# Relational rounds of a graph network on one NeuronCore: edges sorted by type, 14 masked products a batch instead of 56, message rows brought back through DRAM

## The chip, the cores and the metric

One NeuronCore of one Trainium2 chip runs the program; there is no traffic with other cores. The metric is the device time of one execution in microseconds (us). Three runs of the kernel before took 6074.93, 6075.88 and 6081.82 us; the median is 6075.88. TensorE (PE) multiplies matrices into PSUM, VectorE (DVE) and ScalarE (ACT) work element by element on 128 lanes, GpSimd (POOL) here issues the gathers and scales or copies the gathered rows, SyncE (SP) issues the plain DMAs. Every engine runs its own program in order and waits on semaphores.

## The reference

Eight message-passing layers over one graph of 50,000 nodes and 25,000 edges with 128 features; edges are ordered by destination. Destinations are drawn as 50000 u², so they crowd towards node 0. Layers 0 to 2 are SAGE, layer 3 is GIN, 4 and 5 are GCN, and 6 and 7 are the relational layers that the change is about:

```
def _rel_conv(h, W, loop_w, b, src, dst, etype, relu):
    h_rel = jnp.einsum('ni,rio->rno', h, W)
    msg = h_rel[etype, src]
    agg = jax.ops.segment_sum(msg, dst, num_segments=h.shape[0])
    out = agg + h @ loop_w + b
    return jax.nn.relu(out) if relu else out
...
h = _rel_conv(feats, W1, loop_w1, b1, src, dst, etype, relu=True)
h = _rel_conv(h, W2, loop_w2, b2, src, dst, etype, relu=False)
```

So an edge's message is its source's row times the matrix of the edge's type, and the messages are summed by destination. A residual and a layer norm stand behind the second layer.

## The kernel before

**Tiling.** The 8 layers run one after another as rounds 0 to 7; no round begins its gathers before the rows of the last one are stored. A round walks the nodes in 49 steps of two halves of 512 nodes, high nodes first, so the crowded low nodes come last. The edges lie in 196 tiles of 128, in destination order, and 7 tiles make a batch (28 batches). For a half, VectorE makes a one-hot matrix (128 edges x 512 nodes, line 1549) for each tile that can touch the half: 3 for every half (EVERY), then groups of 2 by a list made in the setup. TensorE multiplies each tile's messages, kept as two f16 parts, with that one-hot (lines 1115 and 1117) into `p_agg`, adds the nodes' own rows (line 1148), and ScalarE finishes the half (line 850).

**Batches.** Before a half can use its tiles, their messages must be in `msg`. GpSimd gathers a batch's source rows with one indirect DMA a tile (line 679) into a ring of 4 batches, `raw`. In rounds 0 to 5 a batch is then scaled and split into the two f16 parts. The lists in `lists` say which batches an engine makes behind which half: two in three steps, until all 28 are made at about step 40 of 49, far ahead of the tiles that the items need in mid-round.

**The relational batch.** In rounds 6 and 7 a batch takes five engines. GpSimd gathers 7 tiles and the batch's types, repeated over all lanes (line 751), and copies the rows out of the ring to `edge_v` (line 735) as soon as TensorE has turned the batch ahead. TensorE transposes the 7 tiles into `p_wide` (line 1093) in two parts of 4 and 3 tiles, with a wait between them. For each part VectorE makes 8 copies of the transposed rows, each with all edges but those of one type set to zero (`masks`, line 1514; into `hid` and `more_masked`), and TensorE multiplies every tile of every copy with that type's matrix, adding up in `p_edge` or `p_tr` (`products`, line 1102): 8 x 7 = 56 products in fp32, each two TensorE instructions in the trace. ScalarE rounds the sum to f16 (line 799), VectorE keeps the rest as the low part (`low_part`, line 1523). VectorE's order in a batch is masks of the second part, masks of the next batch's first part, then the two low parts; behind them come the one-hots of the next half.

**Setup.** Before round 0 the kernel computes the lists, counts and inverse degrees on the chip and stores the types as f16 rows to `type_scratch`. SyncE loads the 14 pieces of the GIN round's bond weights at the start of round 1.

## Time and profile before

| | us |
|---|---|
| median of three runs | 6075.88 |
| the profiled execution's own time | 6079.71 |
| its span (first to last instruction) | 6077.9 |
| mean granted TensorE clock, share of full | 0.897 |
| TensorE busy | 4656.6 (77%) |
| VectorE busy | 3350.6 (55%) |
| ScalarE busy | 2417.4 (40%) |
| GpSimd busy | 1919.6 (32%) |

All times are from the profiled execution, counted from the first instruction. Busy time counts neither register and branch instructions nor the issuing of DMAs by SyncE, so a gap on an engine can be such work. A timeline row gives start, duration, engine, source line, operation and tiles, and in brackets the idle time just ahead of it with what ended that idle time. The granted clock is a share of 2.4 GHz; 0.5 stands for 1.2 GHz.

### The profile page before, as it was taken

The numbers are of one execution on the slowest core, as the hardware profiler recorded it, in microseconds if no ns is written. First come the engines' busy times: TensorE is split into PE (matmuls) and PEld (weight loads), VectorE is DVE, ScalarE is ACT, GpSimd is POOL, SyncE is SP. The second block draws the span as 40 slices with busy tenths as digits, with TensorE's granted clock in tenths as the row PEclk, the third lists the DMA queues.
The fourth block names the chain that finished last, engine by engine and source line by source line (L and its number), as shares of the span: only waits on it lengthen the run. The fifth ranks groups of instructions, "written<-read, shape, count | busy, mean of one in ns | idle before, by whom it ended". The sixth has DMA issues, their size and how long they took to land.

```text
span 6077.9 us, 129573 instructions
## 1 busy us (share of the span) xinstructions
PE 4656.6 (77%) x25128; PEld 2989.5 (49%) x25129; DVE 3350.6 (55%) x10510; ACT 2417.4 (40%) x4967; POOL 1919.6 (32%) x1886
## 2 busy tenths in 40 slices
PE   5889688566768888866667478787688897888885
PEld 3555345233335555534444245454566674666662
DVE  4344234355644555536777477775445454676775
ACT  1333233244426777634555255664211111223223
POOL 5550663444113333015440334310332320422310
PEclk9999789788879999987889788898899999899998
DMA  3553466345424444324443255553333333233332
GB/s 102 173 174 142 148 206 213 101 155 160 150 83 130 144 145 144 121 91 129 141 147 126 83 181 184 186 184 115 107 120 106 120 111 122 92 113 114 107 101 97
DMA packets 443920, 815.61 MB, mean 134 GB/s; under 512 B 70873, under 2 KB 76819, under 8 KB 443829
## 3 DMA queue, kind: packets, MB, share of 16 engines
q1 hardware_dynamic: 389172, 697.28, 34.1%
q0 software_dynamic: 54656, 117.32, 7.2%
q8 instruction: 33, 0.54, 0.0%
q14 instruction: 59, 0.48, 0.0%
HBM read 480.10 MB, written 334.22 MB: 134 GB/s over the span
## 4 chain that ended last, share of the span: by engine, by line
PE 44%; issue 18%; DVE 16%; DVEq 8%; another core or an unknown queue 6%; ACT 4%; DMA 2%; ACTq 2%; POOL 1%; SPq 1%; POOLq 0%
PE p_agg L1115 8%; PE p_agg L1117 7%; PE p_edge L1102 6%; PE p_agg L1148 5%; PE p_tr L1102 5%; DVE onehot L1549 3%; DVE stats L1636 3%; PE p_wide L1235 2%; PE p_agg L1141 2%; DVEq L371 2%; PE p_dense L1191 2%; DVE u L1675 2%; DVEq L1549 2%; PE p_wide L1179 1%
## 5 line engine op out<-in xcount | busy, mean ns | idle before, releaser
L1115 PE MATMUL p_agg<-onehot,msg 128*128 128x512 f16 (+1 forms) x2848 | 1197.7, 421 | 767.7 <-DVE onehot L1549 464.8
L1549 DVE TENSOR_SCALAR onehot<-iota,dst_f,negbase 128x512 f16<-128x512 f16 (+1 forms) x2848 | 1053.3, 424 | 989.0 <-issue 400.7
L679 POOL DMA_INDIRECT raw<-node_s,src_i x980 | 960.3, 980 | 1848.1 <-DMA node_s<-o 698.6
L1117 PE MATMUL p_agg<-onehot,msg 128*128 128x512 f16 (+1 forms) x2848 | 1200.0, 421 | 26.9 <-issue 26.5
L1115 PEld LDWEIGHTS p_agg<-onehot,msg 128*128 x2848 | 291.8, 102 | 1148.9 <-issue 1016.1
L679 POOL DMA_INDIRECT raw<-node_x,src_i x392 | 381.3, 973 | 639.5 <-DMA feature<-more_masked 305.0
L1148 PE MATMUL p_agg<-h_in,w 128*128 128x512 f32 x784 | 468.6, 682 | 89.5 <-issue 47.6
L880 ACT ACTIVATE o<-v_ring,nmr,rstd 128x128 f32 (+1 forms) x1176 | 472.2, 482 | 59.6 <-DVE nmr L1652 49.0
L1636 DVE BATCH_NORM_STATS2 stats<-v_ring 128x6 f32 (+1 forms) x1960 | 417.7, 280 | 51.2 <-DVE v_ring L1626 19.0
L1117 PEld LDWEIGHTS p_agg<-onehot,msg 128*128 x2848 | 292.2, 103 | 287.1 <-issue 121.2
L1514 DVE SCALAR_TENSOR_TENSOR hid<-type_in,p_wide 128x512 f32<-128x512 f32 (+2 forms) x456 | 260.1, 618 | 294.9 <-PE p_edge L1102 176.7
L899 ACT ACTIVATE u<-v_ring,nmr,rstd 128x128 f32 (+1 forms) x784 | 312.5, 480 | 173.6 <-DVE nmr L1652 125.5
L850 ACT ACTIVATE u<-p_agg,bias 128x512 f32<-128x512 f32 x196 | 134.7, 687 | 600.8 <-PE p_agg L1148 589.9
L850 ACT ACTIVATE u<-p_agg,sage_bias 128x512 f32<-128x512 f32 x196 | 133.7, 682 | 477.2 <-PE p_agg L1148 249.4
L735 POOL COPY edge_v<-raw 128x896 f32<-128x896 f32 x56 | 52.0, 928 | 845.1 <-PE p_wide L1093 831.7
L1514 DVE SCALAR_TENSOR_TENSOR more_masked<-type_in,p_wide 128x512 f32<-128x512 f32 (+2 forms) x456 | 269.5, 619 | 56.5 <-PE p_edge L1102 39.8
L1235 PEld LDWEIGHTS p_wide<-w,u 128*128 128x128 f32 x1568 | 216.9, 203 | 161.9 <-issue 93.8
L1626 DVE TENSOR_TENSOR v_ring<-p_dense,res_in 128x512 f32 (+1 forms) x196 | 135.5, 691 | 282.2 <-PE p_dense L1191 152.0
L1141 PEld LDWEIGHTS p_agg<-hid,h_in 128*128 128x128 f32 x1568 | 252.2, 231 | 60.8 <-issue 44.2
L865 ACT ACTIVATE std<-mv,eps_col 128x8 f32<-128x8 f32 x245 | 73.2, 299 | 492.2 <-DVE mv L1641 361.4
L1235 PE MATMUL p_wide<-w,u 128*128 128x128 f32 x1568 | 223.2, 289 | 55.5 <-ACT u L850 55.5
L1141 PE MATMUL p_agg<-hid,h_in 128*128 128x128 f32 x1568 | 256.8, 315 | 10.4 <-issue 10.4
(260 smaller groups left out, 7803.1 us busy)
## 6 DMA issues: line engine op xcount, KB each, us to landing
node_s<-o SPq DMA_DIRECT2D x392, 256.0 KB
h_in<-feature SPq DMA_DIRECT2D x392, 256.0 KB
feature<-u SPq DMA_DIRECT2D x294, 256.0 KB
node_x<-o SPq DMA_DIRECT2D x294, 256.0 KB
res_in<-node_x SPq DMA_DIRECT2D x294, 256.0 KB
h_in<-node_s SPq DMA_DIRECT2D x196, 256.0 KB
h_t<-dinv_scratch SPq DMA_DIRECT2D x196, 256.0 KB
h_in<-in_x SPq DMA_DIRECT2D x98, 256.0 KB
```

What stands on the lines that cost most here:

```text
L679: nc.gpsimd.indirect_dma_start(out=raw[:, (e % RING) * BATCH + j, :], out_offset=None, in_=src_d, in_offset=bass.IndirectOffsetOnAxis(ap=s ...
L880: last = nc.scalar.activation(o[:, b, :], tile_ap(v_ring, (it % 2) * BLOCKS + b), ACT.Identity, bias=nmr[0][:, b:b + 1], scale=rstd[0][:, ...
L899: last = nc.scalar.activation(u[:, b, :], tile_ap(v_ring, (it % 2) * BLOCKS + b), ACT.Identity, bias=nmr[0][:, b:b + 1], scale=rstd[0][:, ...
L1102: last = nc.tensor.matmul(related[part][:, j * D:(j + 1) * D], masked[m][:, j * P:(j + 1) * P], w[:, m, :], start=m == 0 and j == 0, stop= ...
L1115: nc.tensor.matmul(p_agg[:, a, :], tile_ap(msg, t, 0, D), oh, start=first, stop=True, skip_group_check=True)
L1117: return nc.tensor.matmul(p_agg[:, a, :], tile_ap(msg, t, D, 2 * D), oh, start=False, stop=True, skip_group_check=True)
L1141: last = nc.tensor.matmul(p_agg[:, a, b * P:(b + 1) * P], h_in[:, 4 * a + b, :], scaled_ident if k == 3 else two_ident, start=False, stop= ...
L1148: nc.tensor.matmul(p_agg[:, a, :], w[:, REL if rel else 3 if k == 1 else 5, :], half_buf(h_in, a), start=False, stop=True, skip_group_chec ...
L1235: last = nc.tensor.matmul(p_wide[:, a, b * D:(b + 1) * D], u[:, 4 * a + b, :], w[:, 2 if k == 0 else 4, :], start=True, stop=True)
L1514: V.scalar_tensor_tensor(out=masked[m][:, cols], in0=flat(type_in[:, bass.ds(e % RING, 1), j0 * P:j1 * P]), scalar=float(m), in1=p_wide[:, ...
L1549: return V.tensor_scalar(tile_ap(onehot, slot), iota[:, :], dst_f[:, bass.ds(t, 1)], negbase[:, bass.ds(it * 2 + a, 1)], ALU.subtract, ALU ...
L1636: last = V.bn_stats(stats[0][:, b, :], tile_ap(v_ring, (it % 2) * BLOCKS + b))
```

## The change

**A sort on the chip.** A new function `sort_types` runs on TensorE and VectorE between round 1 and round 2. For every batch of 896 edges it finds each edge's place in the order of types: one-hots of the 8 types, 8 fp32 products of 392 columns that count the edges before each one, sums over the batch's tiles, then `place_i`, the row at which an edge's message will lie. It moves the source indices into that order (`sorted_i`) with 196 small f16 products, for which VectorE makes 28 comparisons of 896 columns (`in_row`). In sorted order a tile holds only a run of neighbouring types, so 14 (tile, type) pairs, called slots, cover 7 tiles and 8 types (7 + 8 - 1). The tiles of the 14 slots are packed in two words a batch (`slot_rows`). TensorE waits for the end of the sort before it goes on to round 2. SyncE stores the sorted types and slots behind round 2 and loads the slot words at the start of round 3; the types' load moves to the start of round 1, and the 14 bond loads from round 1 to round 3, since `bond` now shares a buffer with `edge_v`. The setup loses two transposes, a copy and a store.

**The relational batch.** A mask is now one slot: 128 columns instead of 512 or 384, 14 a batch instead of 16, and TensorE makes 14 products a batch instead of 56. Addresses come from the slot words, through registers, on both engines. The two parts become one: one wait, 7 turns in a row, one semaphore for all 14 masks, one f16 rounding and one low part of 896 columns, both into a buffer `stage`.

**The way back.** The messages are now in type order, while the one-hots want destination order. ScalarE's queue stores a batch to `edge_scratch` in DRAM (458,752 bytes), and GpSimd gathers it back with 7 more indirect DMAs (`bring_back`), in the order of `place_i`. TensorE's items wait for the gather of the last batch they need (`backed`). TensorE, VectorE and ScalarE run batches two further ahead of their halves than before (`batch_later`): 3 batches before the first half where there was 1, the last about three steps earlier.

GpSimd's program in mid-round 6, one batch before (`copied`, `low` and `turned_edges` are semaphores of the copy, the low part and the turns; `gathered0` to `gathered3` those of the ring's places):

```order
L735 COPY edge_v<-raw 128x896 [waits turned_edges,gathered0]
L679 DMA raw<-node_x,src_i 128x128 [waits copied]
L679 DMA raw<-node_x,src_i 128x128 x6
L751 DMA type_in<-type_scratch 128x896 [waits low]
L735 COPY edge_v<-raw 128x896 [waits turned_edges,gathered1]
```

and after (`taken` is the copy's semaphore now, `staged` that of the store to DRAM, `backed` that of the gathers from it; `more_masked` holds the copied rows):

```order
L742 DMA raw<-node_x,sorted_i 128x128 [waits taken]
L742 DMA raw<-node_x,sorted_i 128x128 x6
L756 DMA type_in<-type_scratch 128x896 [waits masked_done]
L764 COPY more_masked<-raw 128x896 [waits turned_edges,gathered2]
L771 DMA msg<-edge_scratch,place_i 128x256 [waits backed,staged]
L771 DMA msg<-edge_scratch,place_i 128x256 x6
```

Between one copy and the next GpSimd now issues 15 DMAs instead of 8, and the first of the added 7 waits for the store of the batch two back.

VectorE's program at the end of a relational batch before (`high` is ScalarE's f16 rounding):

```order
L1514 SCALAR_TENSOR_TENSOR more_masked<-type_in,p_wide 128x512 [waits masked_used]
L436 REGISTER_ALU
L1523 ISA [waits high]
L1523 REGISTER_ALU
L1523 TENSOR_TENSOR msg<-p_edge,msg 128x4x128
L436 REGISTER_ALU
L1523 ISA [waits high]
L1523 REGISTER_ALU
L1523 TENSOR_TENSOR msg<-p_tr,msg 128x3x128
```

and a batch after, up to its second mask:

```order
L1748 ISA [waits high]
L1748 ISA
L1748 TENSOR_TENSOR edge_buf<-p_pair,edge_buf 128x7x128
L426 ISA
L426 TENSOR_LOAD slot_words
L458 REGISTER_ALU
L1738 ISA [waits turned_edges]
L1738 REGISTER_ALU
L1738 ISA x2
L1738 SCALAR_TENSOR_TENSOR hid<-type_in,colf,p_wide 128x128
L1738 REGISTER_ALU x2
L1738 ISA x2
```

The low part now stands ahead of the masks, the masks wait for the whole batch's turns, and four register instructions stand ahead of nearly every mask.

The diff, cut to its core (the sort's arithmetic between these pieces is a chain of some 60 further VectorE instructions on 28 to 1568 columns):

```diff
+SLOTS = BATCH + REL - 1
...
-        edge_v = sb("edge_v", [P, BATCH, D])
+        edge_buf = sb("edge_buf", [P, 2 * BATCH, D])
+        edge_v, bond = edge_buf[:, 0:BATCH, :], edge_buf[:, BATCH:2 * BATCH, :]
+        stage = edge_buf[:, :, :].bitcast(F16)
...
+        masked = [hid[:, n // 8, n // 4 % 2, n % 4 * P:(n % 4 + 1) * P] for n in range(SLOTS)]
...
+        related = flat(p_pair[:, :, :])
...
+        def slot_list(eng, kind, e):
+            first, second = nc.values_load_multi_w_load_instructions(
+                slot_words[0:1, bass.ds(e * 2, 2)], engines=[kind], min_val=0, max_val=(1 << 31) - 1,
+                skip_runtime_bounds_check_because="slots that the setup computes")[1]
+            return first, second
...
+        def batch_later(eng, e):
+            return eng.snap(((e + 2 - ((e + (32 - BATCHES)) >> 5) - ((e + (33 - BATCHES)) >> 5)).with_bounds(min_val=0, max_val=BATCHES) & 31).with_bounds(min_val=0, max_val=BATCHES))
...
                 if r == 1:
+                    sp.dma_start(type_i, A["edge_type_8"]).then_inc(types_in, 16)
+                if k == 3:
                     for dst_ap, src_ap in bond_weights:
                         sp.dma_start(dst_ap, src_ap).then_inc(bond_in, 16)
+                    sp.dma_start(slot_words[0:1, 0:2 * BATCHES], slot_dram.rearrange("(o b) c -> o (b c)", o=1)).then_inc(slots_in, 16)
...
+                    if rd.layer == 2:
+                        sp.wait_ge(rows_of_types_ready, 1)
+                        sp.dma_start(type_dram, type_rows).then_inc(types_stored, 16)
+                        sp.dma_start(slot_dram, slot_rows[:, :]).then_inc(types_stored, 16)
+                        sp.wait_ge(types_stored, 32)
...
+            def typed_edges(r, src_d):
+                q = S[r]
+                def gather(e):
+                    if e >= RING:
+                        wait(pool, q.batch_in, e - RING + 1)
+                    gather_batch(r, src_d, e, sorted_i)
+                    if e >= RING:
+                        wait(pool, q.masked_done, e - RING + 1)
+                    pool.dma_start(type_in[:, e % RING, :], type_dram[e:e + 1, :].partition_broadcast(P)
+                                   ).then_inc(gathered[e % RING], 16)
+                def hand_over(e):
+                    slot = e % RING
+                    pool.wait_ge(gathered[slot], 16 * (per_batch[r] * (e // RING + 1) + landed_before[r]))
+                    if e:
+                        wait(pool, q.et_done, e)
+                    nc.gpsimd.tensor_copy(edge_fixed, raw[:, slot * BATCH:(slot + 1) * BATCH, :]
+                                          ).then_inc(q.batch_in.semaphore, 1)
+                def bring_back(e):
+                    wait(pool, q.staged, 16 * (e + 2))
+                    wait(pool, q.backed, 16 * BATCH * e)
+                    for t in range(e * BATCH, (e + 1) * BATCH):
+                        nc.gpsimd.indirect_dma_start(
+                            out=msg[:, t, :], out_offset=None, in_=edge_dram[0:(e + 1) * BATCH * P, :],
+                            in_offset=bass.IndirectOffsetOnAxis(ap=place_i[:, t:t + 1], axis=0),
+                        ).then_inc(q.backed.semaphore, 16)
+                pool.wait_ge(places_ready, 1)
+                for e in range(2):
+                    gather(e)
+                    hand_over(e)
+                gather(2)
+                for e in range(BATCHES):
+                    if e + 3 < BATCHES:
+                        gather(e + 3)
+                    if e + 2 < BATCHES:
+                        hand_over(e + 2)
+                    elif e + 2 == BATCHES:
+                        wait(pool, q.et_done, BATCHES)
+                        pool.sem_inc(q.batch_in.semaphore, 1)
+                    bring_back(e)
...
+                        wait_apart(act, q.masked_used, e + 2)
+                        nc.scalar.activation(stage[:, mine, 0:D],
+                                             related[:, 0:BATCH * D].rearrange("p (j d) -> p j d", d=D), ACT.Copy
+                                             ).then_inc(q.hi_done.semaphore, 1)
+                        wait_apart(act, q.lo_done, e + 1)
+                        wait_apart(act, q.staged, e * 16 + 16)
+                        nc.scalar.dma_start(
+                            edge_dram[bass.ds(e * (BATCH * P), BATCH * P), :].rearrange("(p j) d -> p j d", j=BATCH),
+                            stage[:, mine, :]).then_inc(q.staged.semaphore, 16)
...
+            def sort_types():
+                wait(pe, S[1].rows_copied, NHALF)
+                wait(pe, S[1].feature_done, NHALF)
+                pe.wait_ge(types_to_pe, 1)
+                for n, (before_p, all_p) in enumerate(zip(rank_banks, total_banks)):
+                    two = of_type[:, n * 2 * TILES:(n + 1) * 2 * TILES]
+                    nc.tensor.matmul(before_p, earlier_rows, two, start=True, stop=True)
+                    last = nc.tensor.matmul(all_p, ones[:, :], two, start=True, stop=True)
+                last.then_inc(types_pe, 1)
+                pe.wait_ge(types_to_pe, 2)
...
+                for e in range(BATCHES):
+                    pe.wait_ge(rows_found, e + 1)
+                    for j in range(BATCH):
+                        last = nc.tensor.matmul(moved_sources[:, e, :, :], in_row[e % 3][:, j, :],
+                                                sources[:, e * BATCH + j, :, :], start=e == 0 and j == 0, stop=True,
+                                                skip_group_check=True)
+                    last.then_inc(sources_moved, 1)
+                pe.wait_ge(types_to_pe, 4)
...
-                    for part in range(2):
-                        wait_apart(pe, q.lo_done, e * 2 + (part - 1))
-                        products(e, part)
-                        turn_edges(e + 1, part)
...
+                    products(e)
+                    turn_edges(e + 1)
+                def turn_edges(e):
+                    wait_apart(pe, q.batch_in, e + 1)
+                    for j in range(BATCH):
+                        last = nc.tensor.transpose(turned_batch[:, j * P:(j + 1) * P],
+                                                   edge_fixed[:, j, :], ident[:, :])
                     last.then_inc(q.et_done.semaphore, 1)
...
+                def products(e):
+                    these = slot_list(pe, PT, e)
+                    wait_apart(pe, q.lo_done, e)
+                    wait_apart(pe, q.masked_done, e + 1)
+                    nc.tensor.matmul(related[:, 2 * HALF - 1:2 * HALF], ident[:, :], ident[:, 0:1], start=True, stop=True,
+                                     skip_group_check=True)
+                    for n in range(SLOTS):
+                        tile = slot_tile(pe, these, n)
+                        last = nc.tensor.matmul(
+                            related[:, bass.ds(tile, D)], masked[n],
+                            w_flat[:, bass.ds((n * D - tile).with_bounds(min_val=0, max_val=(REL - 1) * D), D)],
+                            start=n == 0, stop=True, skip_group_check=True)
+                    last.then_inc(q.masked_used.semaphore, 1)
...
+                    if rel:
+                        last_batch = pe.snap(((((t0 + (i1 - i0) * GROUP + (EVERY - 1)).with_bounds(
+                            min_val=0, max_val=TILES - 1) * ROW7) >> 16) & 31).with_bounds(
+                            min_val=0, max_val=BATCHES - 1))
+                        wait_apart(pe, q.backed, last_batch * (16 * BATCH) + 16 * BATCH)
...
+            def sort_types():
...
+                V.tensor_scalar(earlier_rows, colf[:, :], rowf[:, 0:1], None, ALU.is_gt)
+                link(V.tensor_copy(type_f, type_i))
+                for m in range(REL):
+                    V.tensor_scalar(of_type[:, m * TILES:(m + 1) * TILES], type_f, float(m), None, ALU.is_equal)
+                V.drain().then_inc(types_to_pe, 1)
...
+                link(V.tensor_tensor(in_column, place_row.unsqueeze(2).to_broadcast(wide),
+                                     colf[:, 0:BATCH].unsqueeze(1).to_broadcast(wide), ALU.is_equal))
+                for h, part in enumerate((source_high, source_low)):
+                    link(V.tensor_tensor(sources[:, :, h, :], in_column, part.unsqueeze(2).to_broadcast(wide), ALU.mult))
+                for e in range(BATCHES):
+                    if e >= 3:
+                        dve.wait_ge(sources_moved, e - 2)
+                    V.tensor_tensor(in_row[e % 3], colf[:, 0:P].unsqueeze(1).to_broadcast([P, BATCH, P]),
+                                    place_col[:, e * BATCH:(e + 1) * BATCH].unsqueeze(2).to_broadcast([P, BATCH, P]),
+                                    ALU.is_equal).then_inc(rows_found, 1)
...
+                link(V.tensor_copy(by_tile(place_col), moved_sources[:, :, 0, :]))
+                V.tensor_tensor(by_tile(sorted_i[:, :]), by_tile(place_col), moved_sources[:, :, 1, :], ALU.add
+                                ).then_inc(places_ready, 1)
+                V.drain().then_inc(types_to_pe, 1)
...
+                def masks(e):
+                    these = slot_list(dve, PT, e)
+                    wait_apart(dve, q.et_done, e + 1)
+                    for n in range(SLOTS):
+                        tile = slot_tile(dve, these, n)
+                        last = V.scalar_tensor_tensor(
+                            out=masked[n],
+                            in0=types_flat[:, bass.ds((e % RING) * (BATCH * P) + tile, P)],
+                            scalar=colf[:, bass.ds((n - (tile >> 7)).with_bounds(min_val=0, max_val=REL - 1), 1)],
+                            in1=turned_batch[:, bass.ds(tile, P)], op0=ALU.is_equal, op1=ALU.mult)
+                    last.then_inc(q.masked_done.semaphore, 1)
+                def low_part(e):
+                    mine = bass.ds((e % 2) * BATCH, BATCH)
+                    wait_apart(dve, q.hi_done, e + 1)
+                    V.tensor_tensor(stage[:, mine, D:2 * D], related[:, 0:BATCH * D].rearrange("p (j d) -> p j d", d=D),
+                                    stage[:, mine, 0:D], ALU.subtract).then_inc(q.lo_done.semaphore, 1)
...
-                        masks(e, 1)
-                        masks(e + 1, 0)
-                        low_part(e, 0)
-                        low_part(e, 1)
+                        low_part(e)
+                        masks(e + 1)
...
-                early_batches(dve, PT, batch)
+                    dve.wait_ge(slots_in, 16)
+                    masks(0)
+                early_batches(dve, PT, batch, rel)
```

## Rows read from the trace of the kernel before

**Rows 1.** Busy us by stretch: PE, PEld, DVE, ACT, POOL; then clock, DMA share.
```profile
1135.00:1770.00 635.00, 436.94 (x2691) 220.48 (x2690) 356.45 (x1429) 245.69 (x548) 221.24 (x212) 0.85 0.43 138
...
4290.00:5146.00 856.00, 732.42 (x4627) 550.71 (x4625) 425.30 (x862) 147.70 (x250) 229.45 (x252) 0.92 0.34 112
```

**Rows 2.** GpSimd's copies of round 6: xcount, busy us, mean ns, idle before, releasers.
```profile
L735 POOL COPY edge_v<-raw 128x896 f32<-128x896 f32 x28 | 26.0, 927 | 417.4 <-PE p_wide L1093 409.8 <-DMA type_in<-type_scratch 5.8 <-remote 1.8
```

**Rows 3.** VectorE's lines of round 6 by shape, same columns.
```profile
L1514 DVE SCALAR_TENSOR_TENSOR more_masked<-type_in,p_wide 128x512 f32<-128x512 f32 x112 | 75.4, 687 | 8.0 <-remote 5.8 <-PE p_tr L1102 2.2
...
L1514 DVE SCALAR_TENSOR_TENSOR hid<-type_in,p_wide 128x384 f32<-128x384 f32 x112 | 59.0, 552 | 165.0 <-PE p_edge L1102 124.9 <-remote 39.7
...
L1549 DVE TENSOR_SCALAR onehot<-iota,dst_f,negbase 128x512 f16<-128x512 f16 x288 | 103.2, 414 | 141.3 <-PE p_agg L1148 130.2 <-issue 7.0
...
L1523 DVE TENSOR_TENSOR msg<-p_edge,msg 128x512 f32 x28 | 19.1, 684 | 0.0
```

**Rows 4.** TensorE's turns of round 6, same columns.
```profile
L1093 PE MATMUL p_wide<-ident,edge_v 128*128 128x128 f32 x203 | 32.3, 278 | 18.1 <-POOL edge_v L735 18.1
```

**Rows 5.** TensorE's timeline, one cycle of three steps: start, us, line, tile.
```profile
4707.61 0.39 PE L1115 MATMUL p_agg<-onehot,msg 128*128 128x512 f16 x1
...
4710.67 0.39 PE L1115 MATMUL p_agg<-onehot,msg 128*128 128x512 f16 x1 [0.22 <-issue]
...
4713.26 3.65 PE L1102 MATMUL p_edge<-w,hid 128*128 128x128 f32 x30
...
4730.54 0.39 PE L1115 MATMUL p_agg<-onehot,msg 128*128 128x512 f16 x1
...
4740.42 0.60 PE L1115 MATMUL p_agg<-onehot,msg 128*128 128x512 f16 x1 [0.38 <-issue]
...
4748.71 3.74 PE L1102 MATMUL p_edge<-w,hid 128*128 128x128 f32 x32
...
4762.19 0.39 PE L1115 MATMUL p_agg<-onehot,msg 128*128 128x512 f16 x1
```

**Rows 6.** GpSimd's timeline, start of round 7.
```profile
5155.66 1.11 POOL L679 DMA_INDIRECT raw<-node_s,src_i  x1 [158.16 <-DMA node_s<-o]
...
5167.73 0.93 POOL L735 COPY edge_v<-raw 128x896 f32<-128x896 f32 x1 [2.86 <-DMA type_in<-type_scratch]
...
5181.93 0.99 POOL L679 DMA_INDIRECT raw<-node_s,src_i  x1 [0.16 <-issue]
...
5191.32 0.98 POOL L679 DMA_INDIRECT raw<-node_s,src_i  x1 [0.30 <-issue]
```

**Rows 7.** All gathers of round 6: shortest, median, longest ns, first, last start.
```profile
L679 POOL DMA_INDIRECT raw<-node_x,src_i x196: 940/944/1089, 4293.9 to 4954.5; - x196
```

**Rows 8.** TensorE's timeline: first item of round 6, last products of rounds 6 and 7.
```profile
4338.15 0.60 PE L1115 MATMUL p_agg<-onehot,msg 128*128 128x512 f16 x1 [11.82 <-issue]
...
5039.68 2.84 PE L1102 MATMUL p_tr<-w,more_masked 128*128 128x128 f32 x24
...
5915.81 2.84 PE L1102 MATMUL p_tr<-w,more_masked 128*128 128x128 f32 x24
```

**Rows 9.** Timeline of the border between rounds 1 and 2.
```profile
1111.07 2.10 PE L1235 MATMUL p_wide<-w,u 128*128 128x128 f32 x16
...
1130.09 1.09 DVE L1544 TENSOR_TENSOR msg<-raw,msg  x1 [15.72 <-ACT msg L804]
...
1132.42 0.26 PE L1112 MATMUL p_dense<-ecol,onehot 128*128 x4 [19.25 <-issue]
...
1151.36 1.02 PE L1148 MATMUL p_agg<-h_in,w 128*128 128x512 f32 x2
...
1176.06 2.06 PE L1148 MATMUL p_agg<-h_in,w 128*128 128x512 f32 x2 [0.41 <-issue]
```

**Rows 10.** A VectorE operation of 196 columns in the setup.
```profile
L1374 DVE TENSOR_TENSOR u<-ew,ecol 128x196 f32<-128x196 f32 x1 | 0.4, 361 | 0.0
```

**Rows 11.** DMA issues by queue: tile, issues, KB each, median us to landing.
```profile
w<-in_L_gnn_W SPq DMA_DIRECT2D x2, 512.0 KB, 3.6
```

273 lines of the change are left out of this document (168 added, 105 removed).

## Prediction

> **What bounds the kernel now.** I read the granted clock and busy times by stretch first, then GpSimd's lines, VectorE's lines, a timeline of TensorE in mid-round, and the ends of the rounds. The change works in rounds 6 and 7 and on the border of rounds 1 and 2; elsewhere it moves a few DMAs. In round 6 TensorE is busy 732 of 856 us, VectorE 425, GpSimd 229 [rows 1]. GpSimd's copies wait 410 us for TensorE's turns [rows 2], so GpSimd is early and TensorE late. Round 6 runs from its first gather at 4293.9 to the first of round 7 at 5155.66, which is 861.8 us, and round 7 from there to the span's end, 922.2 [rows 6, 7]: together 1784. Each has three parts. The start of round 6, up to the first item at 4338.15, is 44.3 us [rows 8]; I take the same for round 7. From there to the end of the last products lie 27 batches: 704.4 us in round 6 (to 5042.5) and 718.7 in round 7 (to 5918.65), 26.1 and 26.6 a batch. The tails without batches are 113.1 and 159.3.
>
> The timeline shows a cycle of three steps with two batches, 4707.61 to 4762.19, 54.6 us [rows 5]. Products and turns fill 4713.26 to 4730.54 and 4748.71 to 4762.19, 17.3 and 13.5, or 15.4 a batch. What is left, 5.7 and 18.2, is three steps at 7.9.
>
> **TensorE's part of a batch.** A run of 32 product instructions takes 3.74 us [rows 5], 0.117 each; a product is two, so 0.234. The new product has its addresses from registers, with three register instructions ahead, which no row prices. It cannot be cheaper than 0.234; at the half clock it would be 0.47, and I take 0.47 as the upper end. I choose 0.33, nearer the row: 14 x 0.33 = 4.6. Seven turns were 32.3/28 = 1.15 [rows 4] and stay. With 0.2 for the small extra product and the loaded words the batch is 6.0 instead of 15.4: 9.4 saved.
>
> **VectorE's part.** It made 16 masks, eight at 0.687 and eight at 0.552 [rows 3], 9.9 a batch, part by part beside the products. Now all 14 masks lie behind the turn, and the low part ahead of them. From the two shapes a column costs (687 - 552)/128 = 1.05 ns, so 128 columns are 0.28 if nothing but columns counts; that is the lower end. The upper end is 0.55, the price at 384 columns, for the four register instructions ahead of each mask are in no row. I take 0.44, a little above the middle on their account: 6.2 us. In front stands a low part of 896 columns, 1.09 by the same operation elsewhere [rows 9], behind them the next half's three one-hots at 0.41 [rows 3]. So about 8.4 us lie between TensorE's batch and the one-hots of a half, while the half that TensorE does meanwhile is 3.06 long (4707.61 to 4710.67) [rows 5]. TensorE then waits some 5.3. That wait takes the place of part of what was saved: 26.4 - 9.4 + 5.3 = 22.3 us a batch.
>
> **GpSimd's part.** Seven gathers and the types' DMA go from 5181.93 to 5191.32 [rows 6], 9.39. The seven gathers back have no row; at 0.944 [rows 7] and 0.30 between two [rows 6] they are 8.75. Their rows are 512 bytes, as the source rows are. With the copy, 1.1, GpSimd needs 19.3 us a batch where it needed 10.5. It is below 22.3, so it hides, but it is the floor: T, the time a batch takes, lies between 19.3 and 25.8 (both upper prices: 22.3 + 2.0 + 1.5).
>
> **A new wait.** The gathers back stand in GpSimd's queue behind the next copy, and they wait for the store of that batch. After the products come the f16 rounding (about 1), the low part (1.09) and the store, 3.6 by the nearest transfer, 512 KB [rows 11]: 5.7 us. Queued behind them are the next batch's gathers, whose copy TensorE's turns wait for. With a lag of 1.6 us of GpSimd behind TensorE the wait is 5.7 - 1.1 - 1.6 = 3.0, and 19.3 + 3.0 = 22.3: the two can run at one pace without a loss. The items also wait for `backed`, but the lists make batches far ahead, and two more now.
>
> **Starts and tails.** Three batches instead of one precede the first item. On GpSimd that is 5 gathers with types (46.9), 4 copies (4.4), two waits for landing at 2.86 [rows 6] and one set of gathers back (8.75), then a turn: 68 us instead of 44. For this, 25 batches remain in the steps instead of 27, and the last ends three steps earlier: the tails grow by 3 x 7.9 in round 6 and, in the ratio of the tails, 3 x 11.1 in round 7, to 136.8 and 192.6. Both rounds together: 136 + 329 + 50 T = 465 + 50 T. With T = 22.3 that is 1580 instead of 1784: -204.
>
> **The sort.** It stands in nobody's shadow: TensorE ends round 1 at 1113.2 and begins round 2 at 1132.4 [rows 9]; now it waits for the sort. Eight fp32 products of 392 columns are 8 x 0.78 = 6.2 us by the 512-column one at 1.02, 12.6 by that at 2.06 [rows 9]; 8 taken, to 1121. VectorE then has 36 operations of 896 columns at 1.09 [rows 9] (28 comparisons, 8 for the type rows), 39.2; six of 1372 to 1568 at 1.7 to 1.9 by columns, 10.8; eight of 392 at 0.57, 4.6; 21 of 196 to 224 at 0.36 [rows 10] to 0.4, 8; and some 20 small ones, 4.4: 67 us, to 1188. TensorE's 196 small products run beside the comparisons. With the first one-hots round 2 starts at 1191.5, 59 us later. Part returns: GpSimd gathers meanwhile, so the ring is full, whereas now two neighbouring halves of the second step lie 24.7 us apart (1151.36 to 1176.06 [rows 9]), against 635/98 = 6.5 for a mean half [rows 1]. I take 17 back, net +42 (30 to 59). The type stores between rounds 2 and 3 and the moved bond loads lie beside round 3's first gathers (8.75); +1, up to 3.
>
> **Sum.** -204 + 42 + 1 = -161. The profiled execution's own 6079.7 becomes 5919; it stands 3.8 above the median of the runs shown, so against the median 5915. The change pays until T is 22.3 + 161/50 = 25.5.
>
> **Rivals.**
> *The clock falls.* In round 2, TensorE was busy 437 of 635 us, 69%, and was granted 0.85; in round 6, at 86%, 0.92 [rows 1]. After the change it is busy 732 - 28 x 9.4 = 469 of some 755, 62%. About 16 us of a batch's time is then TensorE's, and 16 x (1/0.85 - 1/0.92) = 1.4, so T = 23.7: 5985. For it: after an idle 11.8 us the first item of round 6 takes 0.60 instead of 0.39, the half clock [rows 5, 8], and within the cycle at 4740.42 too. Against it: steps without batches run at the full clock in places already. The Trainium skill, "TensorE: Matmul & The Clock Gate", section "HAM oscillation", says that waits between bursts of matmuls bring the clock down again and again; the trace agrees with these rows (0.60 against 0.39).
>
> *GpSimd is the floor* (faster): masks at 0.28 and products at 0.25 leave 19.3 to 20 for T; at 19.6 the sum is -296 and the time 5780. For it: the two lower ends are real prices per column. Against: register instructions are not free.
>
> *VectorE holds up the gathers.* If every gather waited for one comparison of 0.41 [rows 3], 14 of them add 5.7: GpSimd's cycle is 25.0, the sum -26, the time 6050. Against it: 196 gathers of round 6 lie between 940 and 1089 ns [rows 7], beside 288 one-hots, so none waited a whole one. The Trainium skill, "SBUF — State Buffer", section "SBUF: two separate sides", says that while VectorE runs an operation in a two-port mode GpSimd is locked out and cannot write the descriptors of its DMAs; by it the doubled gathers would be slowed. The trace disagrees (940 to 1089).
>
> *Slower: GpSimd and TensorE in series.* One queue holds copy, gathers back and next gathers, each with a wait on the other engines. If no lag builds up, a batch is the gathers 9.4, copy 1.1, turn 1.15, products 4.6, rounding to store 5.7 and gathers back 8.75, 30.7 in a row. At T = 27.5, about midway between this and the point 25.5 from which it decides, the time is 6175, in full 6335. For it: two batches in three steps come unevenly (23 and 32 us apart [rows 5]). Against it: copies and gathers run two to three batches ahead, and a lag of a few us is enough.
>
> **How the numbers follow.** Forecast, T between 20.8 and 23.2 (5840 to 5960): 0.43. Clock down or masks and products near their upper ends (5960 to 6020): 0.20. Floor (5760 to 5840): 0.11. Gathers held up, or T of 24.4 to 25.2 (6020 to 6064): 0.09. No change, within 0.2% or 12 us, which is about what a measurement of this kernel can tell from none: 0.04. Slower: 0.13. So faster has 0.83. The range from 5800 to 6070 leaves out about a fifth, most of it above.
>
> **What would show it.** In the changed profile: 14 product pairs a batch near 4.6 us; masks near 0.3 busy at a pace of 0.44; GpSimd's cycle of 15 DMAs near 19.3 plus waits on `staged` and the turns; the first item 68 us behind the first gather; TensorE idle behind VectorE's one-hots about 5 us a batch; the first matmul of round 2 some 78 us behind the last of round 1. The forecast is wrong if products or masks run at 0.5 or more, if GpSimd's waits reach 6 us a batch, or if the sort costs 100.

## The result: 9% slower, and the profile after

The changed kernel takes 6638.41 us (median of 8 runs, 6623.33 to 6661.27), the kernel before 6082.31 (8 runs). The ratio is 1.091 with the interval 1.0888 to 1.0933. The prediction was 5915, with a range up to 6070. The profiled execution took 6624.39, 544.7 more than the 6079.7 of before. The first gather of round 6 stands at 4318.90 instead of 4293.9, so 25 us come from all that lies ahead (the sort), and 520 from rounds 6 and 7: 2303.7 us instead of 1784.

Rounds 6 and 7 after, busy time by stretch (PE, PEld, DVE, ACT, POOL; then clock, DMA share, GB/s):

```profile
4319.00:5430.00 1111.00, 599.04 (x2319) 365.71 (x2320) 298.24 (x780) 140.84 (x221) 415.55 (x448) 0.73 0.33 109
5444.00:6600.00 1156.00, 613.78 (x2317) 364.05 (x2317) 492.20 (x1741) 245.56 (x548) 414.84 (x448) 0.74 0.32 104
```

TensorE has less to do than in [rows 1] (599 us for 732), but in a longer time and at a clock of 0.73 instead of 0.92. VectorE is busy 298 instead of 425. GpSimd's busy time rose from 229 to 416. No engine is busy for more than 54% of the stretch. A batch takes 34.3 us in round 6 and 34.8 in round 7, from the first item to the last products, where the prediction had 22.3 and the kernel before 26.1 and 26.6.

What the engines wait for between 4440 and 5300 (us in total, times, longest), TensorE's and GpSimd's rows:

```profile
PE p_agg L1241 <- issue: 196.7, 46, 9.4
PE p_agg L1241 <- DVE onehot L1770: 119.0, 17, 7.5
PE p_pair L1227 <- issue: 59.5, 24, 5.2
...
POOL more_masked L764 <- PE p_wide L1214: 290.5, 23, 17.6
...
POOL msg L771 <- DMA edge_scratch<-edge_buf: 130.3, 25, 24.1
```

GpSimd is not late: its copies still wait for TensorE's turns, 290.5/23 = 12.6 us each. Ahead of the gathers back it waits 130.3/25 = 5.2 us for the store, where the prediction had 3.0. The foreseen wait is there too, TensorE for VectorE's one-hots, in 17 spells of 7.0. But most of TensorE's idle time is "issue", waiting for nothing that the profile shows: 197 us ahead of items and 60 ahead of products. In before the two lines had 22.1 and 17.6 us in a stretch of 600 us.

One cycle of three steps and two batches, 72.2 us long where [rows 5] had 54.6 (start, duration, engine, line, operation, and in brackets the idle time ahead with what ended it; the columns of all timelines here):

```profile
4700.21 0.39 PE L1241 MATMUL p_agg<-onehot,msg 128*128 128x512 f16 x1 [1.99 <-issue]
...
4700.58 0.35 DVE L1738 SCALAR_TENSOR_TENSOR hid<-type_in,colf,p_wide 128x128 f32 x1 [0.41 <-issue]
4701.12 0.35 DVE L1738 SCALAR_TENSOR_TENSOR hid<-type_in,colf,p_wide 128x128 f32 x1 [0.19 <-issue]
...
4711.99 0.60 PE L1241 MATMUL p_agg<-onehot,msg 128*128 128x512 f16 x1 [7.32 <-DVE onehot L1770]
...
4720.47 0.46 PE L1227 MATMUL p_pair<-w,hid 128*128 x2 [2.46 <-issue]
...
4723.49 5.64 PE L1227 MATMUL p_pair<-w,hid 128*128 x26 [2.57 <-issue]
...
4743.79 0.94 POOL L742 DMA_INDIRECT raw<-node_x,sorted_i  x1 [0.30 <-issue]
...
4751.29 0.94 POOL L742 DMA_INDIRECT raw<-node_x,sorted_i  x1 [0.30 <-issue]
4752.23 0.59 POOL L756 DMA_DIRECT2D type_in<-type_scratch  x1
4754.86 0.01 SPq L634 DMA_DIRECT2D node_s<-o  x1
4755.15 0.60 PE L1241 MATMUL p_agg<-onehot,msg 128*128 128x512 f16 x1 [9.12 <-issue]
4755.16 1.06 DVE L1770 TENSOR_SCALAR onehot<-iota,dst_f,negbase 128x512 f16<-128x512 f16 x3 [12.78 <-issue]
...
4763.46 6.08 PE L1227 MATMUL p_pair<-w,hid 128*128 x28
...
4772.36 0.60 PE L1241 MATMUL p_agg<-onehot,msg 128*128 128x512 f16 x1 [2.05 <-issue]
```

Look at 4755. TensorE had stood still for 9.1 us and VectorE for 12.8, with nothing between them to wait for, and both go on 2.3 us after GpSimd's last DMA of a row of 15. What they did meanwhile were register instructions. Those of line 458 (a helper that works out in registers which value a wait needs) on TensorE's sequencer (PEldq), first in the stalled stretch 4746 to 4755.2, then in 4755.2 to 4763 (count: shortest/median/longest in ns):

```profile
L458 PEldq ALU_OP  x5: 14/700/1295, 4745.8 to 4754.9; - x5
L458 PEldq FUSED_REGOPS  x2: 698/712/726, 4749.9 to 4752.8; - x2
...
L458 PEldq ALU_OP  x7: 32/36/36, 4756.5 to 4763.0; - x7
L458 PEldq FUSED_REGOPS  x2: 42/115/188, 4756.7 to 4757.1; - x2
```

A register operation takes 36 ns and, while GpSimd's gathers have been running for some time, 700. The start of round 6 shows the same on VectorE. Its sequencer's instructions for two sets of 14 masks (line 1738): 4354 to 4377.5, with gathers running from 4345, and 4392 to 4400, with gathers only from 4395:

```profile
L1738 DVEq FUSED_REGOPS  x29: 1/98/727, 4354.0 to 4376.8; - x29
L1738 DVEq ALU_OP  x26: 2/45/729, 4354.1 to 4376.7; - x26
...
L1738 DVEq FUSED_REGOPS  x28: 46/101/275, 4392.0 to 4399.2; - x28
L1738 DVEq ALU_OP  x26: 40/45/45, 4392.0 to 4398.9; - x26
```

The first set took 22.7 us (4354.56 to 4377.28), the second 7.2. I call a register or branch instruction slow when it takes over 500 ns, and a run of gathers a stretch in which each starts within 3 us of the one ahead. Counted over the whole trace of after, of the instructions of TensorE, VectorE and ScalarE in the first 4 us of a run under 1% are slow, at 6 to 10 us about 9%, at 12 to 15 us 34%, at 15 to 18 us 71%. Beyond 18 us it is 18%, most of it in long stretches that a multiply or a copy of GpSimd breaks up. Further than 4 us behind a gather there is none. Before has them too: 919 with SyncE's, all by gathers (after: 1,601); between 6 and 10 us of a run 13%. But its runs are mostly 7 gathers, 8.7 us. After puts 7 gathers back and 7 of sources in a row, 17.5 us.

### The profile page after: what moved, and what is told of

The parts are those of the page before. It is cut to its first block, busy times and chain, and to the rows that moved or that the text cites. A ratio compares the mean times of both kernels' runs of the same rounds, so it can differ in the third digit from the quotient of the medians.

```text
span 6622.6 us, 128207 instructions
## 1 busy us (share of the span) xinstructions
PE 4414.7 (67%) x20762; PEld 2632.5 (40%) x20763; DVE 3189.7 (48%) x10460; ACT 2406.4 (36%) x4911; POOL 2306.2 (35%) x2280
## 4 chain that ended last, share of the span: by engine, by line
PE 37%; issue 26%; DVE 15%; DVEq 9%; another core or an unknown queue 5%; ACT 4%; DMA 2%; ACTq 2%; SPq 1%; POOL 1%; POOLq 0%
PE p_agg L1241 7%; PE p_agg L1243 6%; PE p_pair L1227 5%; PE p_agg L1279 4%; DVE onehot L1770 3%; DVE stats L1857 2%; PE p_agg L1272 2%; PE p_wide L1366 2%; DVEq L1738 2%; PE p_dense L1322 2%; DVEq L1770 2%; PE p_wide L1310 2%; DVEq L410 1%; DVE u L1896 1%
## 5 line engine op out<-in xcount | busy, mean ns | idle before, releaser
L1241 PE MATMUL p_agg<-onehot,msg 128*128 128x512 f16 (+1 forms) x2848 | 1250.3, 439 | 1299.4 <-issue 734.9
L742 POOL DMA_INDIRECT raw<-node_s,src_i x784 | 787.5, 1004 | 1479.3 <-DVE msg L1765 681.7
L1243 PE MATMUL p_agg<-onehot,msg 128*128 128x512 f16 (+1 forms) x2848 | 1256.7, 441 | 18.5 <-issue 18.4
L1279 PE MATMUL p_agg<-h_in,w 128*128 128x512 f32 x784 | 495.6, 719 | 73.9 <-DMA h_in<-feature 59.8
L771 POOL DMA_INDIRECT msg<-edge_scratch,place_i x392 | 373.8, 954 | 378.4 <-DMA edge_scratch<-edge_buf 275.6
L1227 PE MATMUL p_pair<-w,hid 128*128 x1568 | 353.6, 379 | 169.3 <-issue 169.1
L1738 DVE SCALAR_TENSOR_TENSOR hid<-type_in,colf,p_wide 128x128 f32 x812 | 282.1, 347 | 239.2 <-issue 196.9
L1227 PEld LDWEIGHTS p_pair<-w,hid 128*128 128x128 f32 x1568 | 292.4, 260 | 221.9 <-issue 194.4
L1748 DVE TENSOR_TENSOR edge_buf<-p_pair,edge_buf 128x896 f32 x56 | 61.1, 1092 | 606.1 <-ACT edge_buf L896 597.5
L742 POOL DMA_INDIRECT raw<-node_x,sorted_i x196 | 186.0, 949 | 353.9 <-DMA feature<-more_masked 294.7
L742 POOL DMA_INDIRECT raw<-node_x,src_i x196 | 194.6, 993 | 275.1 <-DMA node_x<-o 213.6
```

The costliest lines, as they stand in the source:

```text
L742: nc.gpsimd.indirect_dma_start(out=raw[:, (e % RING) * BATCH + j, :], out_offset=None, in_=src_d, in_offset=bass.IndirectOffsetOnAxis(ap=i ...
L771: nc.gpsimd.indirect_dma_start(out=msg[:, t, :], out_offset=None, in_=edge_dram[0:(e + 1) * BATCH * P, :], in_offset=bass.IndirectOffsetOn ...
L1227: last = nc.tensor.matmul(related[:, bass.ds(tile, D)], masked[n], w_flat[:, bass.ds((n * D - tile).with_bounds(min_val=0, max_val=(REL - ...
L1241: nc.tensor.matmul(p_agg[:, a, :], tile_ap(msg, t, 0, D), oh, start=first, stop=True, skip_group_check=True)
L1243: return nc.tensor.matmul(p_agg[:, a, :], tile_ap(msg, t, D, 2 * D), oh, start=False, stop=True, skip_group_check=True)
L1279: nc.tensor.matmul(p_agg[:, a, :], w[:, REL if rel else 3 if k == 1 else 5, :], half_buf(h_in, a), start=False, stop=True, skip_group_chec ...
```

## The experiments

The theory after this result: **a long run of GpSimd's indirect gathers holds up the instructions of all other engines**, little in its first microseconds and much beyond eight. Its rivals: the register addresses of masks and products cost the time; or the added bytes and rows do; or GpSimd is late. T is the time of a batch in rounds 6 and 7, from the first item to the end of the last products, over 25 batches (27 in kernels made from before). Each ratio is against the kernel before on the same chip. Below the row of after, the kernel before had medians of 6068 (first four runs), 5937 (the next four), 5936 (three) and 6076 (the last), so times in us belong to their group. A comparison of ratios across groups holds what the chips do differently, which no run measures; only differences of several points are rested on.

| kernel | gathers a batch, most in a row | ratio | T |
|---|---|---|---|
| after | 14, 14 | 1.091 | 34.3 / 34.8 |
| no gathers back | 7, 7 | 1.0291 [1.0259, 1.0324] | 26.7 / 28.2 |
| no gathers | 0 | 1.0148 [1.0115, 1.018] | 26.2 / 27.9 |
| fixed addresses | 14, 14 | 1.0389 [1.0356, 1.0422] | 28.8 / 30.0 |
| before, more gathers | 14, 14 | 1.0864 [1.0832, 1.0896] | 35.2 / 35.7 |
| plain DMAs back | 7, 7 | 1.039 [1.0364, 1.0417] | 27.3 / 29.0 |
| after, split once | 14, 11 | 1.0776 [1.0747, 1.0805] | 32.2 / 32.6 |
| before, 4 + 3 | 7, 4 | 0.9845 [0.9818, 0.9872] | 22.7 / 24.7 |
| before, batches first | 7, 7 | 1.0248 [1.0224, 1.0272] | (apart) |
| after with pauses | 14, at most 6.3 us | 1.0466 [1.0423, 1.0508] | 28.6 / 29.6 |
| before, 7 + 7 | 14, mostly 7 | 1.0505 [1.0473, 1.0537] | 29.2 / 31.7 |
| fixed addresses, no gathers | 0 | 0.941 [0.938, 0.9439] | 17.8 / 19.6 |
| before, 4 + 3 in all rounds | 7, 4 | 0.949 [0.9461, 0.9518] | 22.7 / 24.8 |

**No gathers back** (`after` with `bring_back` giving only its signal):

```diff
-                    for t in range(e * BATCH, (e + 1) * BATCH):
-                        nc.gpsimd.indirect_dma_start(out=msg[:, t, :], ...).then_inc(q.backed.semaphore, 16)
+                    pool.sem_inc(q.backed.semaphore, 16 * BATCH)
```

> The changed kernel without the gathers back: the 7 indirect DMAs a batch that bring the message rows into destination order are left out in both relational rounds (the items then use old rows); every wait and semaphore stays. In the changed kernel's trace all instructions of the engines' programs that take 0.7 us instead of 0.04 lie while GpSimd gathers. Theory A (gathers under way hold up the other engines' register, branch and wait instructions, and the change doubles the gathers): a batch takes 28 to 30 us instead of 34.5, the time falls by 250 to 350 to about 6340, and TensorE's idle time put down to issue between 4440 and 5300 (274 us) falls by a third to a half. Theory B (the register addresses themselves cost it: masks at a pace of 0.53, products at 0.43): pace and batch stay, only the start gets shorter, 6600. Theory C (GpSimd's queue, with the wait for the store of the batch, sets the pace): a batch falls by the whole 8.75, to 25.8, the time to 6200.

Measured 6245.22, T 26.7 and 28.2. Half of the gathers are gone, and with them 7 us a batch. That is less time than Theory A expected and more than Theory C did, so this run alone does not tell the two apart.

**No gathers at all** (the source gathers go too; only the types' DMA and the copies remain):

```diff
-                    gather_batch(r, src_d, e, sorted_i)
```

> The changed kernel with no gathers at all in the relational rounds (neither source rows nor rows back; old rows are used), types' DMA, copies, waits and semaphores kept. Theory A: no register instruction of 0.7 us is left in these rounds, TensorE's idle time put down to issue falls from 274 us to under 60 in the same stretch, a batch takes 22 to 25 us (VectorE's masks at 0.53 still stand), the time falls by 500 to 650, to about 6050. Theory B: the masks and products keep their pace and the batch 30 us or more: 6450 or more. Theory C: the batch falls to what TensorE and VectorE need, 25 to 26, but slow register instructions stay.

Measured 6165.79, T 26.2 and 27.9, hardly less than with seven, and slower than the 22 to 25 and 6050 of Theory A. Not one instruction of the batch stretches is slow (956 in after). TensorE's waits between 4440 and 5000:

```profile
PE p_agg L1236 <- DVE onehot L1765: 132.0, 24, 7.3
PE p_agg L1236 <- issue: 43.0, 21, 2.1
```

What is left is the foreseen wait for VectorE, 132/(560/26.2) = 6.2 a batch; "issue" has nothing above 2.1. So the second seven gathers, those that make a run long, cost about 6.2% of the kernel before (1.091 against 1.0291, on two chips), some 375 us, and the first seven 79 us (6245 against 6166, on one chip). But even without any the change loses 1.5%: a second term was missed.

**Fixed addresses** (each slot's tile and type are numbers in the program; all gathers stay):

```diff
-                        tile = slot_tile(dve, these, n)
+                        tile = min(n // 2, BATCH - 1) * P
```

> The changed kernel with fixed addresses in the 14 masks and 14 products (slot n always takes tile n/2 and type n - n/2, so the messages are other ones), without the load of the slot words: some 100 register instructions a batch fewer. Theory B (register addresses): masks at 0.35 instead of 0.53, products at 0.25 instead of 0.43, 5.3 us a batch less and no idle time put down to issue left beyond that of the kernel before (2.8 us a batch): 6150 to 6370. Theory A (gathers hold up what the engines still have to read): masks and products get cheaper as in B, but the stalls of 9 us at the items stay, since those are the steps' own registers and branches; 6370 to 6450, and TensorE's idle time put down to issue at the items stays near 200 us between 4440 and 5300.

Measured 6311.89, T 28.8 and 30.0. The two rows that tell what a register address costs, products and masks:

```profile
4701.69 3.37 PE L1226 MATMUL p_pair<-w,hid 128*128 128x128 f32 x28
...
4707.69 2.85 DVE L1735 SCALAR_TENSOR_TENSOR hid<-type_in,p_wide 128x128 f32<-128x128 f32 x14
```

A product is 2 x 3.37/28 = 0.24 us with a fixed address and 2 x 6.08/28 = 0.43 with registers; a mask 2.85/14 = 0.20 against 0.53 from one to the next (0.35 busy). That is 2.7 us on TensorE and 4.6 on VectorE a batch; the mask fell further than the 0.35 expected. The time lies in Theory B's range and below Theory A's, so the register addresses are a cause of their own. The gathers still cost here, as the next kernel shows: from round 6 on 971 instructions are slow, as many as in after (966).

**Fixed addresses and no gathers** (both edits):

> The changed kernel with no gathers in the relational rounds (old rows) and with fixed addresses in masks and products: the two edits of earlier runs together. Without gathers alone a batch took 26.2 and 27.9 us, with masks at a pace of 0.53 and products at 0.43. With fixed addresses masks cost some 0.35 and products 0.25, 2.5 us less on VectorE and 2.5 on TensorE, one behind the other: a batch at 20.5 to 23 us, which is what the prediction had (22.3), and the time 2 to 4% under the kernel before. If instead the order of the work (VectorE's masks ahead of the one-hots) or the half clock holds the batch, it stays at 24 to 26 and the time at that of the kernel before.

Measured 5597.37, T 17.8 and 19.6, below the forecast's 22.3 and below the 20.5 expected here at the least. The ratio falls from 1.0389 to 0.941 by leaving out the gathers, and from 1.0148 by fixing the addresses. Its stretch of 25 batches in round 6, that of the run without gathers alone, and that of after:

```profile
4281.00:4725.00 444.00, 336.39 (x1788) 221.16 (x1787) 168.43 (x591) 107.84 (x169) 35.38 (x46) 0.92 0.49 166
```

```profile
4386.00:5041.00 655.00, 430.15 (x1788) 263.66 (x1786) 221.87 (x591) 108.29 (x169) 33.26 (x45) 0.81 0.33 113
```

```profile
4419.00:5277.00 858.00, 460.56 (x1788) 289.75 (x1786) 227.85 (x591) 108.86 (x169) 347.57 (x375) 0.72 0.34 111
```

The three do the same 1788 matmuls, and the granted clock rises with each stall that goes: 0.72, 0.81, 0.92. The last two differ in the gathers alone, and TensorE is busy 430 us for them without and 461 with, so a stall probably costs more than its own length; no run holds the clock and shows how much.

**The kernel before with seven more gathers** into a buffer that rounds 6 and 7 don't use, ahead of each batch's own. Nothing else of the change is in it:

```diff
+                        for j in range(BATCH):
+                            nc.gpsimd.indirect_dma_start(out=bond[:, j, :], out_offset=None, in_=src_d, ...
+                            ).then_inc(spare_in[r - 6], 16)
```

> The kernel before with 7 more indirect DMAs a batch in the relational rounds, of the same source rows into a buffer that nothing reads, issued behind the copy where the change has its gathers back. GpSimd's cycle grows from 10.5 to 19.3 us, below the 26.4 that a batch takes. Theory A: the other engines' register instructions are slow for twice as long, TensorE's idle time put down to issue in round 6 rises from about 90 us by 60 to 120, the time by 100 to 250, to 6180 to 6330. Theories B and C: nothing but the starts gets longer, 6082 to 6110.

Measured 6600.38, ratio 1.0864: nearly the whole loss of the change, and more than was expected. A run of 14 and the products of fixed addresses beside it:

```profile
4726.16 0.93 POOL L736 COPY edge_v<-raw 128x896 f32<-128x896 f32 x1 [21.32 <-PE p_wide L1104]
...
4727.25 0.99 POOL L742 DMA_INDIRECT bond<-node_x,src_i  x1 [0.16 <-issue]
...
4731.75 3.65 PE L1113 MATMUL p_edge<-w,hid 128*128 128x128 f32 x30
...
4736.56 0.27 PE L1113 MATMUL p_edge<-w,hid 128*128 128x128 f32 x1 [1.17 <-issue]
4738.68 0.27 PE L1113 MATMUL p_edge<-w,hid 128*128 128x128 f32 x1 [1.85 <-issue]
4741.55 0.37 PE L1113 MATMUL p_edge<-w,more_masked 128*128 128x128 f32 x1 [2.59 <-issue]
4743.53 0.94 POOL L680 DMA_INDIRECT raw<-node_x,src_i  x1 [0.30 <-issue]
...
4747.20 5.04 PE L1113 MATMUL p_edge<-w,more_masked 128*128 128x128 f32 x22 [0.36 <-issue]
```

Thirty product instructions go through in 3.65 us beside the run's first gathers. Then, 9 us into it, they come one at a time with 1 to 3 us between them, and once it is over 22 in a row again. GpSimd is 21 us early at its copy, so it is no bound. Theories B and C, which gave this run 6082 to 6110, do not explain it. And it is not registers alone: these products have none.

**Plain DMAs back** (seven DMAs on GpSimd's queue bring the same bytes in the stored order, so messages don't come to their places):

```diff
-                        nc.gpsimd.indirect_dma_start(out=msg[:, t, :], ...
+                        pool.dma_start(msg[:, t, :], edge_dram[t * P:(t + 1) * P, :]).then_inc(q.backed.semaphore, 16)
```

> The changed kernel with the 7 gathers back replaced by 7 plain DMAs of the same 128 rows of 512 bytes each on the same queue, in stored order (so the items get rows in another order). Same bytes, same rows, same places in the queue and the same waits, but no list of row numbers, and 0.6 us of GpSimd's time instead of 0.95 each. If the row lists matter (GpSimd's making of an indirect DMA), a batch is near 27 us and the time near 6250, as without the gathers back; if it is any long run of such row-wise DMAs from GpSimd, a batch stays at 31 to 34 us and the time at 6450 to 6600.

Measured 6173.52, T 27.3 and 29.0, near the 26.7 and 28.2 without any way back; in ratio it is one point above. GpSimd's issue of the seven:

```profile
4603.60 3.71 POOL L771 DMA_DIRECT2D msg<-edge_scratch  x7 [4.06 <-DMA edge_scratch<-edge_buf]
```

The store and the wait for it stand in both kernels. So bringing the same bytes back by plain DMAs costs roughly one point (the two ran on different chips), and bringing them by indirect gathers the five others. That plain DMAs are issued in 3.7 us instead of 8.75, and read the rows in stored order, may be part of the difference; how much, no run tells.

**After, split once** (the source gathers as 4 before the gathers back and 3 behind, with a wait for the masks and the products between):

```diff
+                        gather_some(e + 3)
+                        wait(pool, q.masked_done, e + 2)
                     bring_back(e)
+                        wait(pool, q.masked_used, e + 3)
+                        gather_rest(e + 3)
```

> The whole changed kernel, with GpSimd's gathers of a batch in three short runs instead of one of 14: behind the copy 4 source tiles, then a wait for the next masks, the 7 gathers back, a wait for the next products, the last 3 source tiles and the types. All work stays. In the traces so far the share of slow register instructions (0.7 us instead of 0.04) grows with the time since a run of gathers began: under 1% in its first 4 us, 7 to 16% at 6 to 10 us, 34 to 71% at 12 to 18 us. Theory A, sharpened (a long unbroken run of gathers is what holds the engines up, not their number): a batch falls from 34.5 to 26 to 29 us, near that of the run without the gathers back (26.7), the time to 6230 to 6380. Rival (the number of gathers or of bytes counts): 34 us and 6600 or more, since nothing is left out and two waits are added. Theory C (GpSimd's queue sets the pace): slower, 6700.

Measured 6403.5, ratio 1.0776, T 32.2 and 32.6 instead of the 26 to 29 expected. The first wait had always ended, so a run of 11 gathers (13.8 us) stayed. A shorter run helps a little; three short ones were not reached in this way.

**After with pauses** (all 14 gathers; six `iota` on GpSimd, 2.4 us, behind the third source gather and the fifth gather back):

```diff
+                def pause():
+                    for _ in range(6):
+                        nc.gpsimd.iota(idle_cols, pattern=[[1, 2 * P]], base=0, channel_multiplier=0).then_inc(rested, 1)
+                        pool.wait_ge(rested, paused[0])
```

> The whole changed kernel with two pauses in GpSimd's 14 gathers a batch: 5 gathers back, a pause (6 small index writes, each waited for, some 3 us), 2 gathers back and 3 source tiles, a pause, 4 source tiles and the types. In the first split of the changed kernel the wait for the masks proved no pause (they were long done), 11 gathers ran on end, and a batch took 32.2 instead of 34.3. Here no run is over 6.3 us, GpSimd's own work a batch grows from 19.3 to some 25.5. If the length of a run counts: under 150 slow register instructions a round (511 and 445 before), a batch at 27 to 29.5 us, the time 4 to 6% above the kernel before. If the number of gathers counts: 33 to 35 us and 8 to 9%. If GpSimd's queue sets the pace: slower than the changed kernel, 10 to 12%.

Measured 6228.01, ratio 1.0466, T 28.6 and 29.6. A pause and the gathers round it:

```profile
4701.32 0.99 POOL L783 DMA_INDIRECT msg<-edge_scratch,place_i  x1 [0.30 <-issue]
4702.32 2.41 POOL L757 IOTA hid<- 128x256 int32 x6
4705.01 0.99 POOL L783 DMA_INDIRECT msg<-edge_scratch,place_i  x1 [0.27 <-POOL hid L757]
```

GpSimd does more, and all else goes faster: some 4.4 of the 9.1 points come back by breaking up its gathers with other work.

**The kernel before, 14 gathers as 7 + 7** (as above, with a wait for the next turns between the two sevens):

```diff
+                    if rel and e > 2:
+                        wait(pool, q.et_done, 2 * (e - 1) + 1)
```

> The kernel before with the 7 added gathers a batch of the earlier run (8.6% slower, a batch 35.2 instead of 26.1 us), and one wait more: the source gathers stand behind the first part of the next turns, so 14 gathers on end become 7 and 7. If the length of a run counts: a batch at 26 to 29 us, 1 to 5% above the kernel before. If the number counts: 34 to 36 us and 8 to 9%, or more, as the source gathers come later.

Measured 1.0505 where one run of 14 had 1.0864; T 29.2 and 31.7 for 35.2 and 35.7, above the 26 to 29 expected. The same gathers, dealt out otherwise, though the copy alone parts the sevens at times. From round 6 on it has 148 slow instructions, fewer than the 290 of before, and is still 5% slower. So the length of a run is not all that counts, and the count of slow register instructions does not give the time by itself.

**The kernel before, 4 + 3** (only rounds 6 and 7):

```diff
-                    gather_batch(r, src_d, e)
+                    gather_batch(r, src_d, e, range(4) if rel else range(BATCH))
...
+                        if e > 2:
+                            wait(pool, q.et_done, 2 * (e - 1) + 1)
+                        gather_batch(r, src_d, e, range(4, BATCH))
```

> The kernel before with a batch's 7 source gathers in the relational rounds in two runs, 4 tiles behind the copy and 3 tiles with the types behind the first part of the next turns. Theory A: its runs of 8.4 us cause slow register instructions too (290 in the two rounds' batch stretches), TensorE is idle for issue some 2.8 us a batch; with runs under 5.5 us most of that goes, a batch falls by 1 to 2.5 us, the time by 50 to 130, to 5950 to 6030. Rival (idle time for issue in the kernel before has other causes): 6070, no change.

Measured 0.9845, faster than before by 1.5%, and T 22.7 and 24.7. Slow instructions in its batch stretches are 45, where before has 290.

**The kernel before, 4 + 3 in all rounds of this loop** (in rounds without relations the multiply of the batch ahead stands between the 4 and the 3):

```diff
+                    if not rel:
+                        if e > 2:
+                            hand_over(e - 1)
+                        gather_batch(r, src_d, e, range(4, BATCH))
```

> The kernel before with the seven gathers of a relational item as 4 + 3 (as in the run that measured 0.9845), and now in the rounds without relations too: 4 gathers, then the previous item's multiply, then 3 gathers. Theory A (what costs is the length of a run of gathers, wherever it stands): also the six other rounds lose slow instructions, and the ratio falls below that of 0.9845, to 0.975 to 0.982. Rival (in those rounds GpSimd's or the DMAs' own pace sets the time): the ratio stays at 0.982 to 0.987, or rises above that because the multiply comes later.

Measured 5770.98 against 6076.35, ratio 0.949, more than the theory had promised. A multiply between two groups of gathers, and round 6 by stretch:

```profile
690.01 1.04 POOL L679 DMA_INDIRECT raw<-node_s,src_i  x1 [0.30 <-issue]
691.06 1.70 POOL L742 TENSOR_TENSOR raw<-raw,inv_e 128x896 f32<-128x896 f32 x1
692.92 1.87 POOL L679 DMA_INDIRECT raw<-node_s,src_i  x1 [0.16 <-issue]
```

```profile
4130.00:4903.00 773.00, 682.19 (x4639) 525.71 (x4639) 423.64 (x864) 147.99 (x252) 229.75 (x252) 0.97 0.39 126
```

Round 6 takes 772 us (from 4130.75 to 4903.19) instead of 862, at the clock of 0.97 instead of 0.92 in [rows 1]. It begins at 4130.75 instead of 4293.9. Slow instructions fell from 629 to 448 ahead of round 6 and from 290 to 63 behind it. How much of the early rounds' gain is the shorter runs, and how much that the multiply stands earlier, no run tells apart. The chips differ too: with the same code ahead of round 6, the run with 4 + 3 in rounds 6 and 7 alone began round 6 at 4199.8 and had 509 slow instructions. Of these TensorE, VectorE and ScalarE had 237, and 239 in the run with the multiply between, so fewer slow instructions on these three are not shown to be the early rounds' gain.

**The kernel before, all 28 batches ahead of the steps** (the opposite of hiding a batch in a step):

```diff
-            end = eng.snap(((word >> 24) & 31).with_bounds(min_val=1, max_val=BATCHES))
+            end = BATCHES if first else eng.snap(((word >> 24) & 31).with_bounds(min_val=1, max_val=BATCHES))
```

> The kernel before with all 28 batches of a relational round made ahead of its first step, instead of two in three steps. Gathers then lie beside the products alone, which are long straight runs of TensorE, and the 49 steps run without gathers. By Theory A: 28 batches at 13.5 to 15 us (TensorE's products and turns) are 380 to 420, then 49 steps at 5.7 to 8 us with heavier ones at the end, 320 to 400: a round takes 750 to 860 us instead of 862 and 922, and the time is 5850 to 6050. Rival (steps and batches fill each other's gaps, which the split loses): 6100 to 6250.

Measured 6079.56, ratio 1.0248. The expected 5850 to 6050 was missed: alone, a batch took 17.1 us. Steps and batches fill each other's gaps, so the steps' 7.9 and the batches' 15.4 of the prediction are not free of each other.

## Why the prediction was wrong

1. **The sum for T lacked a term.** It priced GpSimd's 14 gathers by GpSimd's own time, found 19.3 below 22.3 and called them hidden. GpSimd is indeed not late. But a run of 17.5 us holds up the others' instructions. T falls by 34.6 - 27.45 = 7.1 us a batch without the gathers back and by 34.6 - 27.05 = 7.5 without any (means of both rounds), and the prediction charged nothing for it. Seven more gathers alone make the kernel before 8.6% slower. Together with the next step this turned the sign, and either is enough: with all gathers and fixed addresses the ratio is 1.0389, without gathers and with register addresses 1.0148, without both 0.941.
2. **Product and mask were mis-sized.** 0.33 was taken for a product and 0.43 measured; 0.44 for a mask and 0.53 measured. Both are within the bounds given (0.47 and 0.55), near their upper ends. In the prediction's own sum they add 14 x 0.10 + 14 x 0.09 = 2.7, so T = 25.0, nearly the break-even of 25.5. The text said that this alone could turn it: "wrong if products or masks run at 0.5 or more", and masks did. The lower end of 0.28 for a mask was too high, as one with a fixed address takes 0.20. With 0.24 and 0.20 the same sum gives 22.3 - 14 x 0.09 - 14 x 0.24 = 17.7, and 17.8 and 19.6 were measured without gathers: the rest of the sum held there.
3. **The clock** was a rival at 0.85 and 1.4 us a batch; it came to 0.81 without gathers and 0.72 with them, over the batches of round 6. 25.0 + 1.4 = 26.4, or 27.4 by the same sum at 0.81, and without gathers 26.2 and 27.9 were measured. So the three terms come to about T without gathers, but the third is an estimate, not a run that held the clock.
4. **Starts and tails** had the right form and wrong sizes: starts 99.8 and 99.5 instead of 68, tails 167.1 and 208.6 instead of 136.8 and 192.6. In the start the masks of the second batch alone lost 15 us beside the gathers. Of the 705 us between 5919 and 6624, T has 50 x 12.3 = 614, starts 63, tails 46, and the sort's better figure gives 18 back.
5. **The sort** cost 25 instead of 43 by these two profiles. Between profiles of the experiments that share a chip, round 6 begins 18 to 26, 33, and 44 to 60 us later with the sort than without, so 43 is not refuted. Its main piece came as priced, 28 comparisons in 29.64 us, 1.06 each:

```profile
1150.30 29.64 DVE L1683 TENSOR_TENSOR more_masked<-colf,v_ring 128x896 f16<-128x896 f32 x28
...
1153.52 1.69 POOL L742 DMA_INDIRECT raw<-node_s,src_i  x1 [0.30 <-issue]
```

6. **VectorE holding up the gathers** as a rival was refuted for the rounds: the gathers back took 942 to 1096 ns. During the sort's comparisons, though, a gather took 1.69 instead of 0.94 (row above). The section "SBUF: two separate sides" of the Trainium skill's "SBUF — State Buffer" says that VectorE in some of its operations locks GpSimd out of a port that they share; the sort's comparisons agree (1.69). In round 6 no gather back waited so (942 to 1096), and whether VectorE's operations there are of that kind no run shows, so the prediction's row of 940 to 1089 did not speak against the rule either. The harm went the other way, from the gathers to the others, and no rival had that.
7. **GpSimd and TensorE in series**, the rival on the slow side with 6175 to 6335, was not it, though GpSimd's waits of 12.6 and 5.2 us a batch passed the 6 us that the prediction named as a sign of being wrong. GpSimd waits 12.6 us at each copy because TensorE is late, and plain DMAs with the same wait for the store stand at 1.039. The chance of 0.13 for a slower kernel rested on this road, and the loss came by another.

Open remains why an instruction takes 0.7 us there. The section "Instruction fetch mechanics" of the Trainium skill's "Runtime: NRT & Kernel Launch" says that a taken branch out of the loaded pages waits for a DMA that fetches instructions. By it the stalls would show packets on the instruction queues. After's queues had few in the whole execution (packets, MB, share):

```profile
q8 instruction: 30, 0.49, 0.0%
q14 instruction: 67, 0.55, 0.0%
```

97 packets stand against 1,601 slow instructions, plain register operations among them, so that road is not supported here; none other was tested.

## What to carry to other kernels

Price GpSimd's indirect gathers not only on GpSimd: look in the trace at the register instructions of the other engines while a long run of gathers is under way, and if they take 0.7 us, deal the gathers out in groups of 3 or 4 with other work between (0.9845 here). A register address costs at every instruction (here 0.19 us a product, 0.33 a mask), so a change that makes a few large operations into many small ones with addresses must be summed with that price. Where one engine's idle time is "issue" and another engine's ends at the same moment, look for what a third one was doing.

## What the runs showed of the hardware

- Register instructions of 36 to 45 ns take 700 to 730 ns, and matmuls with fixed addresses come 1 to 3 us apart, late in a run of indirect gathers. Of the register and branch instructions 34% are slow at 12 to 15 us of a run and 71% at 15 to 18; further than 4 us behind a gather there is none.
- Seven plain DMAs of GpSimd in place of seven indirect ones take most of it back (1.039 for 1.091, T 27.3 for 34.3).
- Breaking up GpSimd's gathers twice a batch by 2.4 us of other work of its own made the kernel faster, 1.0466 for 1.091.
- The kernel before, unchanged in its arithmetic, gained 1.5% from gathers as 4 + 3 in rounds 6 and 7, and 5.1% with 4 + 3 in the other rounds too, where the multiply also stands earlier.
